# Expert layers: the operands of their sums in two float32r parts, inner rows kept in one of four PSUM banks up to the split, and the middle layer's gates on GpSimd

## The diff under test

The sums take float32r parts too. ScalarE rounds the inner rows to their high part, VectorE subtracts it from the rows for the low part, and a sum is three matmuls (two in l2m). Until that subtraction the inner rows stay in the PSUM bank of their product: Gelu, gate and multiplication write back to it, and in the gated layers the second product goes into the same bank after Silu has read the first. The products run three or four steps ahead of the sums. All weights of a set are split: in l0m by GpSimd, in l1m by ScalarE and GpSimd, in l2m by ScalarE with one rounding copy. GpSimd multiplies by the gates in l1m as well. The split of the tokens is a rounding copy and a subtraction. Around them, the statistics of the context move from l0m to the attention layer before it (CX), and the preparation of the last layer's weights and positions moves from the stretch behind l1m's start to the attention layer before it.

```diff
 EXPERTS = [
     dict(name="l0m", steps=32, group=4, halves=1, gated=False, up=P, wcols=2 * P + 1, gates=32, front=5),
-    dict(name="l1m", steps=8, group=2, halves=2, gated=True, up=4 * P, wcols=6 * P, gates=8, front=4),
-    dict(name="l2m", steps=17, group=2, halves=1, gated=True, up=2 * P, wcols=3 * P, gates=32, front=9),
+    dict(name="l1m", steps=8, group=2, halves=2, gated=True, up=4 * P, wcols=6 * P, gates=8, front=5),
+    dict(name="l2m", steps=17, group=4, halves=1, gated=True, up=2 * P, wcols=3 * P, gates=32, front=8),
 ]
+AHEAD = {"l0m": 3, "l1m": 4, "l2m": 4}
+UP_AHEAD = 3
+BEHIND = {"l0m": 1, "l1m": 2, "l2m": 2}
...
+            pass
...
         shifted = [sb(f"shifted{s}", [P, BANK]) for s in range(2)]
...
         h_all = sb("h_all", [P, 4 * BANK])
+        h_high, h_low = ([h_parts[:, BANK * (2 * n + t):BANK * (2 * n + t) + BANK] for t in range(2)] for n in range(2))
         hT = [h_all[:, BANK * s:BANK * s + BANK] for s in range(4)]
...
         y_high, y_low = parts[:, 0:2048], parts[:, 2048:4096]
-        w_high = [parts[:, 4096 + 1024 * s:4608 + 1024 * s] for s in range(2)]
-        w_low = [parts[:, 4608 + 1024 * s:5120 + 1024 * s] for s in range(2)]
+        def weights_part(n, s, low, lo, hi):
+            if n == "l1m":
+                if lo >= BANK:
+                    at = BANK * s + 2 * P * low - BANK
+                    return w2_parts[:, at + lo:at + hi]
+                at = 4096 + 1024 * s + BANK * low
+            else:
+                at = 4096 + BANK * s + 2 * P * low
+            return parts[:, at + lo:at + hi]
...
+            def gate(M, i, s, c, h):
+                n, q, at = M["name"], step_no(M, i, s, c, h), (c * M["halves"] + h) % 4
+                if n == "l1m" and set_is(M, i, s, 1) and c == h == 0:
+                    pool.wait_ge(gated, CHUNKS * M["halves"])
+                pool.wait_ge(acted, q + 1)
+                if c % 2 == 0 and h == 0:
+                    pool.wait_ge(gate_loaded[s % 2][c // 2], 16 * gate_loads(M, i, s))
+                pool.tensor_tensor(act_sb[at][:, :], gate_rows[n][s % 2][:, BANK * c:BANK * c + BANK], act_sb[at][:, :], ALU.mult)\
+                    .then_inc(gated, 1)
+            def rest_of_weights(M, i, s, lo, hi):
+                at = set_at["l1m"] + s + M["group"] * i
+                if lo == 0:
+                    if set_is(M, i, s, 1):
+                        pool.wait_ge(w_split, at)
+                    pool.wait_ge(w_high_made, at + 1)
+                return pool.tensor_tensor(weights_part("l1m", s, 1, lo, hi), wslot(M, s)[:, lo:hi], weights_part("l1m", s, 0, lo, hi),
+                                          ALU.subtract)
...
+            def first_weights(i, s, beside=None):
+                M, at = EXPERTS[0], set_at["l0m"] + s + EXPERTS[0]["group"] * i
+                if set_is(M, i, s, 2):
+                    pool.wait_ge(w_split, at)
+                pool.wait_ge(w_loaded[s], 16 + 16 * i)
+                high, raw = weights_part("l0m", s, 0, 0, 2 * P), wslot(M, s)[:, 0:2 * P]
+                pool.tensor_tensor(loaded[:, 1:2], loaded[:, 0:1], loaded[:, 0:1], ALU.mult)
+                pool.tensor_copy(high, raw).then_inc(w_high_made, 1)
+                pool.wait_ge(w_high_made, at + 1)
+                pool.tensor_tensor(weights_part("l0m", s, 1, 0, 2 * P), raw, high, ALU.subtract).then_inc(w_split, 1)
...
+            with pool.Fori(1, EXPERTS[0]["steps"] // EXPERTS[0]["group"] - 1) as i:
+                for s in range(4):
+                    first_weights(i, s)
...
+            w3 = W3N[:, :].rearrange("p (n m) -> p n m", m=32)
...
+            def by_steps():
+                pool.wait_ge(in_w3, 16)
+                pool.wait_ge(step("l3.w3_steps"), 1)
+                link(pool.tensor_tensor(w3, w3, wide(W3R[:, :], 36, 32), ALU.mult))
+            def whole_steps():
+                link(pool.tensor_scalar(W3N[:, :], W3N[:, :], MAGIC, MAGIC, ALU.add, ALU.subtract))
+            def in_range():
+                link(pool.tensor_scalar(W3N[:, :], W3N[:, :], 7.0, -8.0, ALU.min, ALU.max))
+            def as_weights():
+                pool.tensor_tensor(w3, w3, wide(W3S[:, :], 36, 32), ALU.mult).then_inc(step("l3.w3"), 1)
             two_layers(pool, "POOL", "l1x", attention(LAYERS[2]), "l1f", attention(LAYERS[3]),
-                       ahead={("l1f", 2): lambda: later_tokens("l1f")})
+                       ahead={("l1f", 2): lambda: later_tokens("l1f")},
+                       after={("l1f", 2): places, ("l1f", B - 3): by_steps, ("l1f", B - 2): whole_steps, ("l1f", B - 1): in_range,
+                              ("l1f", B): as_weights})
...
+            def gate_l1m(i, s, c, h):
+                M = EXPERTS[1]
+                if set_is(M, i, s, 0):
+                    return
+                gate(M, i, s, c, h)
+                after_it = later(M, i, s, c, h, CHUNKS * M["halves"])
+                if after_it and (c, h) == (2, 0):
+                    rest_of_weights(M, after_it[0], after_it[1], 0, BANK)
+                if after_it and (c, h) == (2, 1):
+                    rest_of_weights(M, after_it[0], after_it[1], BANK, BANK + 2 * P).then_inc(w_split, 1)
+            def gate_l2m(i, s, c, h):
+                if not set_is(EXPERTS[2], i, s, 0):
+                    gate(EXPERTS[2], i, s, c, h)
...
+            sets(pool, EXPERTS[1], gate_l1m)
...
-            M = EXPERTS[2]
-            def gate(i, s, c, h):
-                if set_is(M, i, s, 0):
-                    return
-                q, cols = step_no(M, i, s, c, h), slice(BANK * c, BANK * c + BANK)
-                pool.wait_ge(acted, q + 1)
-                if c % 2 == 0:
-                    pool.wait_ge(gate_loaded[s % 2][c // 2], 16 * gate_loads(M, i, s))
-                pool.tensor_tensor(act_sb[c][:, :], gate_rows["l2m"][s % 2][:, cols], act_sb[c][:, :], ALU.mult).then_inc(gated, 1)
-            sets(pool, M, gate)
+            sets(pool, EXPERTS[2], gate_l2m)
...
                     if M["gated"]:
-                        act.wait_ge(h_made, q - 3 - CHUNKS)
-                        act.activation(act_sb[at][:, :], hid_bank[(c * H + h) % 2][:, :], ACT.Silu).then_inc(acted, 1)
+                        act.wait_ge(whole, q - 3 - CHUNKS)
+                        act.activation(act_sb[at][:, :], hid_bank[at][:, :], ACT.Silu).then_inc(acted, 1)
                     else:
-                        if not set_is(M, i, s, 0):
-                            act.wait_ge(sum_done, q - 3)
-                        act.activation(hT[at][:, :], hid_bank[at][:, :], ACT.Gelu,
+                        act.activation(hid_bank[at][:, :], hid_bank[at][:, :], ACT.Gelu,
                                        bias=wslot(M, s)[:, 2 * P:2 * P + 1]).then_inc(acted, 1)
...
+                    behind = later(M, i, s, c, h, -BEHIND[n])
+                    if behind:
+                        round_step(*behind)
+                    prepare(i, s, c, h)
+                    if H > 1 and set_is(M, i, s, -1):
+                        take(c * H + h - 5)
...
+                def round_step(i, s, c, h):
+                    q, at = step_no(M, i, s, c, h), c * H + h
+                    if n == "l0m" and set_is(M, i, s, 0):
+                        act.wait_ge(acted, q + 1)
+                    else:
+                        act.wait_ge(whole, q + 1 - CHUNKS)
+                    if not (n == "l0m" and set_is(M, i, s, 0) and at < 2):
+                        act.wait_ge(sum_done, q - 1)
+                    act.activation(h_high[at % 2], hid_bank[at % 4][:, :], ACT.Copy).then_inc(h_rounded, 1)
...
+                def prepare(i, s, c, h):
+                    if n == "l1m" and (c, h) == (2, 0):
+                        to = later(M, i, s, c, h, CHUNKS * H)
+                        if to:
+                            ti, ts = to[0], to[1]
+                            act.wait_ge(w_loaded[ts], 16 * (8 + 1) + 16 * ti)
+                            if not set_is(M, i, s, 0):
+                                act.wait_ge(sum_done, step_no(M, i, s, 0, 0))
+                            act.activation(weights_part(n, ts, 0, 0, BANK), wslot(M, ts)[:, 0:BANK], ACT.Copy)
+                            act.activation(weights_part(n, ts, 0, BANK, BANK + 2 * P), wslot(M, ts)[:, BANK:BANK + 2 * P], ACT.Copy)\
+                                .then_inc(w_high_made, 1)
+                    if n == "l2m" and c == 0:
+                        to = later(M, i, s, c, h, CHUNKS)
+                        if to:
+                            ti, ts = to[0], to[1]
+                            if set_is(M, i, s, 0):
+                                act.wait_ge(w_split, set_at[n] + 1)
+                            act.wait_ge(w_loaded[ts], 16 * (13 if ts < 2 else 9) + 16 * ti)
+                            act.activation(weights_part(n, ts, 0, 0, 3 * P), wraw[ts][:, :], ACT.Copy).then_inc(w_split, 1)
...
-                for at in (CHUNKS * H - 2, CHUNKS * H - 1):
```

(174 more changed lines are left out.)

173 lines of the change are left out of this document (90 added, 83 removed).

## The program it belongs to

```python
# l0m: 31 routed experts and a shared one, 128 inner features, Gelu
shared = jax.nn.gelu(an @ sh_w1 + sh_b1, approximate=False) @ sh_w2 + sh_b2
...
h = jax.nn.gelu(jnp.einsum('bsd,edh->besh', an, re_w1) + re_b1[None, :, None, :], approximate=False)
routed = jnp.einsum('bse,besh,ehd->bsd', gates, h, re_w2) + jnp.einsum('bse,ed->bsd', gates, re_b2)
return shared + routed + an + attn_out

# l1m: 8 experts, 256 inner features, two of them per token
for e in range(E):
    w1 = w13[e, :FFN]
    w3 = w13[e, FFN:]
    g = jax.nn.silu(h @ w1.T) * (h @ w3.T)
    out = out + jnp.einsum('tf,hf->th', g, w2[e]) * wfull[:, e:e + 1]

# l2m: 32 experts of 64 inner features (bfloat16 weights), four per token, with a capacity, and a shared one
h = jax.nn.silu(jnp.einsum('ecd,edi->eci', xe, W1)) * jnp.einsum('ecd,edi->eci', xe, W3)
ye = jnp.einsum('eci,eid->ecd', h, W2)
...
out = out + jax.nn.silu(X @ sw1.T) * (X @ sw3.T) @ sw2.T
```

## Where the time went without the edit

| | |
|---|---|
| time, median of 3 runs | 1435.8 us (1435.15 to 1435.86) |
| profiled execution: its time, its span | 1436.13 us, 1434.3 us |
| TensorE matmuls busy | 1261.2 us (88%) |
| VectorE busy | 947.2 us (66%) |
| ScalarE busy | 734.1 us (51%) |
| GpSimd busy | 463.3 us (32%) |
| chain that ended last, by engine | PE 62%, ACT 15%, DVE 12%, issue 6% |
| mean granted clock of TensorE | 0.964 |

### One profiled run, no edit

The page is one execution under the profiler, slowest core; times in us unless marked ns, Lnnn a source line. Parts: engine busy times, 40 slices in busy tenths (PEclk is TensorE's granted clock), DMA queues, the critical chain, the costliest instruction groups (busy, mean ns, idle before and its releaser), DMA issues.

```text
span 1434.3 us, 29451 instructions
## 1 busy us (share of the span) xinstructions
PE 1261.2 (88%) x9750; PEld 909.9 (63%) x9750; DVE 947.2 (66%) x2187; ACT 734.1 (51%) x2129; POOL 463.3 (32%) x520
## 2 busy tenths in 40 slices
PE   4989899999989999997989999988996999998834
PEld 3767677777864666656777777765664566666513
DVE  3766766766767555566767656667767786556687
ACT  3566455655643444445777677752221233335584
POOL 6600376666635000024222333212004116774100
PEclk9999999999999999999999999999998899999977
DMA  8000000000003555530000000002223017550001
GB/s 282 9 7 23 1 2 1 0 0 0 1 2 133 189 189 195 186 127 23 1 0 1 2 1 0 0 1 72 80 81 121 0 33 183 162 165 6 0 0 30
DMA packets 37440, 82.91 MB, mean 58 GB/s; under 512 B 5074, under 2 KB 18514, under 8 KB 37236
## 3 DMA queue, kind: packets, MB, share of 16 engines
q1 hardware_dynamic: 37364, 81.94, 18.4%
HBM read 80.27 MB, written 1.64 MB: 57 GB/s over the span
## 4 chain that ended last, share of the span: by engine, by line
PE 62%; ACT 15%; DVE 12%; issue 6%; SPq 2%; DMA 1%; POOL 1%; ACTq 0%; DVEq 0%; POOLq 0%
PE score_bank L1448 15%; ACT h_all L943 10%; PE f_bank L1481 7%; PE score_bank L1310 5%; PE f_bank L1227 5%; PE turn_bank L1326 4%; PE turn_bank L1481 4%; PE out_bank L1481 4%; PE out_bank L1366 3%; PE out_bank L1335 2%; PE score_bank L1301 2%; SPq L534 2%; DVE top_score L1774 1%; PE out_bank L1375 1%; DVE work L1786 1%
## 5 line engine op out<-in xcount | busy, mean ns | idle before, releaser
L1448 PE MATMUL score_bank<-parts 128*128 128x512 f32 x1040 | 389.8, 497 | 2.3 <-ACT work L1041 1.5
L943 ACT ACTIVATE h_all<-score_bank,top_score 128x128 f32<-128x128 f32 x896 | 281.8, 401 | 114.7 <-DVE top_score L1774 114.6
L1448 PEld LDWEIGHTS score_bank<-parts 128*128 128x128 f32 x1040 | 198.3, 192 | 152.5 <-issue 116.2
L1774 DVE TENSOR_REDUCE top_score<-score_bank 128x4 f32<-128x512 f32 x224 | 143.1, 681 | 134.6 <-PE score_bank L1310 134.6
L1481 PE MATMUL f_bank<-h_all,wset 128*128 128x512 f32 x260 | 137.0, 609 | 21.0 <-DVE h_all L1975 15.2
L1036 ACT ACTIVATE h_all<-score_bank,wset 128x512 f32<-128x512 f32 x128 | 87.8, 687 | 118.7 <-PE score_bank L1448 118.6
L1963 DVE TENSOR_TENSOR h_all<-work,h_all 128x512 f32<-128x512 f32 x124 | 91.1, 737 | 85.1 <-ACT h_all L1036 85.1
L1326 PE MATMUL turn_bank<-CF,h_all 128*128 128x128 f32 x512 | 82.0, 283 | 38.8 <-DVE work L1786 21.2
L708 POOL TENSOR_TENSOR small<-small,half_neg 128x4 f32<-128x4 f32 (+4 forms) x25 | 37.6, 1508 | 211.9 <-DVE small L1749 96.9
L1326 PEld LDWEIGHTS turn_bank<-CF,h_all 128*128 128x128 f32 x512 | 55.7, 142 | 65.3 <-ACT h_all L943 21.7
L1032 ACT ACTIVATE rope_c<-score_bank 128x512 f32<-128x512 f32 x66 | 39.4, 598 | 108.1 <-PE score_bank L1448 95.0
(11 more groups left out here) (394 smaller groups left out, 2592.2 us busy)
## 6 DMA issues: line engine op xcount, KB each, us to landing
work<-gates_l0m SPq DMA_DIRECT2D x62, 512.0 KB, 3.7
W0X<-gates_l2m SPq DMA_DIRECT2D x32, 256.0 KB, 3.8
CTX<-gates_l2m SPq DMA_DIRECT2D x32, 256.0 KB, 3.8
wset<-in_l0m SPq DMA_DIRECT2D x32, 128.5 KB, 3.5
W0X<-gates_l1m SPq DMA_DIRECT2D x8, 512.0 KB, 3.7
wset<-in_l1m SPq DMA_DIRECT2D x8, 384.0 KB, 3.1
CTX<-gates_l1m SPq DMA_DIRECT2D x6, 512.0 KB, 3.6
big<-in_w0f SPq DMA_DIRECT2D x4, 512.0 KB, 8.0
```

Of the source, the lines that this page charges most:

```text
L943: last = act.activation(held[c][:, P * m:P * m + P], score_bank[c][:, P * m:P * m + P], ACT.Exp, bias=top_score[c][:, m:m + 1], **sums)
L1448: last = pe_.matmul(bk[:, :], wt[s % 2][:, col:col + P], y[:, x], start=(part == 0), stop=(part == len(parts_of) - 1))
L1774: dve.tensor_reduce(top_score[c][:, :], split(score_bank[c][:, :], HEADS), AX_X, ALU.max, negate=True)\
```

## On the chip

Run time went down by 3.8%.

The changed kernel takes 1378.9 us in the median of four executions (1375.4 to 1384.3) against 1435.5 us: a ratio of 0.9615, 95% interval 0.9594 to 0.9637, so 56.6 us less. The profiled execution took 1384.3 us, the longest of the four, with a span of 1382.5 us.

What follows compares the result with a forecast made beforehand. TensorE was taken to bound the expert layers before the change, with other engines limiting the gain after. Savings of 19, 14 and 21 us made 54, less about 7 given back: 1389 us predicted, range 1364 to 1422.

Steps and rivals of the forecast that it cites:

- TensorE bound the expert layers, and a sum in parts is cheaper than one in plain float32: Expert layers before the change: TensorE sets the period; a part product costs 0.22 us, a plain float32 sum 0.89 us.
- its floor for TensorE, 1.33 and 2.00 us: First and middle expert layers after the change: the least time per step that TensorE's part products allow, 1.33 and 2.00 us.
- VectorE would bind the first layer, with 1.38 us of operations per step: First expert layer: 1.38 us of VectorE against 1.33 us of TensorE; step estimated at 1.41 us, saving 19 us.
- The middle layer would save 14 us: Middle expert layer: the step falls from 2.22 us to TensorE's 2.00 us over 64 steps, saving 14 us.
- The last layer would take 1.47 us per step, through the gate, and save 21 us: Last expert layer: ScalarE, VectorE, GpSimd and banks held through the gate keep the step at 1.47 us, saving 21 us.
- Fills, drains and moved work would cost 7 us: Around the expert layers: deeper pipeline fills and drains, plus statistics and weight scaling moved into attention layers, give back about 7 us.
- The way to be slower, a hand-over of 1.8 us per step: First and last expert layers: longer engine hand-over with four banks sets a 1.8 us period; 1460 us, chance of slower 0.08.

## Looking back

### Why the prediction's total held while its terms missed

The forecast was 1389 us (1364 to 1422); measured were 1378.9 us, a ratio of 0.9615 (0.9594 to 0.9637). The main cause is the one it named: the sums became cheaper on TensorE, the engine that bound the expert layers. Their steady steps are 0.16, 0.15 and 0.25 us shorter, which over 128, 64 and 68 steps is an estimated 47 us. A second cause it did not see: the change also removed a stall in the middle layer, worth about 17 us there and 14 us on the kernel.

- **TensorE bound the expert layers, and a sum in parts is cheaper than one in plain float32.** This held. In the first expert layer sums started every 1.56 us before and every 1.39 us after. With that layer's sums alone put back to plain float32 (weights split by GpSimd, four banks and the greater distance as after) they started every 1.55 us, that layer took 17.9 us more, and the kernel 1394.2 us, though VectorE had half its work there. In the middle layer, one part product of each sum left out took the step from 2.09 to 1.85 us, again TensorE's price. In the last layer no run put the sums back, so there the cause is argued from the same price. The forecast had 0.22 us for a part product and 0.89 us for a plain sum. Measured were 0.232 us (six make 1.39, nine 2.09) and 0.85 to 0.86 us (1.55 or 1.56 less three part products). So its floor for TensorE, 1.33 and 2.00 us, was 0.06 and 0.09 us too low. The Trainium skill's "FP8 and Floating Point Precision", section "TensorE Precision Notes", has true float32 as four passes through the array; here a plain sum costs about 3.7 times a part product, near that.

- **VectorE would bind the first layer, with 1.38 us of operations per step.** This step failed; that its number (1.41) came near the measured 1.39 is luck. With one part product of each sum left out, that layer's steps fell to 1.20 us, with all of VectorE's work still there. VectorE then starts one operation 0.60 us after another, although each is shown as 0.69 us. So its two operations need no more than 1.20 us, and 1.39 us is TensorE's six part products. Adding up shown durations made the wrong engine the bottleneck.

- **The middle layer would save 14 us.** It saved 31.3. The steady step went from 2.24 to 2.09 us (2.00 forecast), about 9 us. What the forecast missed was a stall near that layer's end in the kernel before: five steps that together took 18.9 us too long. There the load of the last layer's weights came late, and GpSimd's work on them held VectorE up. Moving that load and that work alone into the attention layer ahead took the kernel from 1432.8 to 1418.4 us and the middle layer from 163.0 to 145.9 us. Moving only the load took 6.1 us off the layer (and the kernel from 1431.6 to 1429.8 us); what stayed are VectorE's operations, which took up to 4.2 us each beside GpSimd's, and TensorE's clock behind them. After 8.10 us of waiting for VectorE, TensorE was busy through a step of 4.43 us at a granted clock of 0.50 (1.2 GHz); at 1.00 a step takes 2.24 us. The stretch was open to see: TensorE was busy for 26.3 of 40 us, and its granted clock, 1.00 in the layer's middle, was 0.79 there. The prediction took one undisturbed period for the whole layer. It had this move in the diff, and counted it as a cost only.

- **The last layer would take 1.47 us per step, through the gate, and save 21 us.** It saved 13.1. The mean of its middle steps was 1.53 us, and GpSimd's wait for the first broadcast gates made its third step 5.1 us long. Two kernels with other sums in the earlier layers, but the same last layer, had 3.84 and 3.69 us there, and 104.4 and 104.0 us for the layer in place of 106.9, so 13.1 is at the low end. The gate, GpSimd's multiplication, is not the reason for 1.53: on half the columns it took 0.73 us in place of 1.3, and the mean stayed at 1.528 us. TensorE's six part products would allow 1.39 us, which every other step reaches. In the others, of about 1.65 us, the trace shows TensorE held up: the weight load of the next product waits 0.41 to 0.55 us, mostly for VectorE's subtraction, which frees that product's bank, against 0.08 to 0.18 us in the short ones. Why that wait is long in every second step stays open. Putting VectorE's subtraction ahead of its multiplication there made the steps 1.96 us, by a new ring of waits.

- **Fills, drains and moved work would cost 7 us.** In the profiled execution they cost 17.3 us, of which 10.9 lie between the first layer's last sum and the middle layer's first one: about 3 at the drain, 3 at the end of the attention layers, 4 in the middle layer's fill. At the second of these places the moved work meets VectorE again: an operation on 12 elements per partition took 3.73 us while GpSimd worked on the weights, and its like took 0.17 us right after. The timeline of the kernel after:

```profile
925.01 4.11 POOL L988 TENSOR_SCALAR W1X<-W1X 128x1152 f32<-128x1152 f32 x1
925.06 3.73 DVE L1907 SCALAR_TENSOR_TENSOR small<-small 128x12 f32<-128x12 f32 x1
...
929.03 0.17 DVE L1911 SCALAR_TENSOR_TENSOR small<-small 128x12 f32<-128x12 f32 x1
```

- **The way to be slower, a hand-over of 1.8 us per step.** It did not come about with the order of the change. It was near: the last layer with VectorE's two operations exchanged had 1.96 us per step, and the kernel took 1405.8 us.

The terms missed by 6, 17 and 8 us in the three layers and by 10 us around them, with signs that nearly cancel. That is luck, and it, not the terms, put the total within about 10 us.

### What to carry to other kernels

Read a layer's period over the whole layer before multiplying it by the number of steps: a dip in TensorE's busy share in one slice can be worth more than the change in the steady step. Take an engine's floor from the distance of starts where it runs without a gap, not from the sum of shown durations. Put GpSimd's long operations on SBUF where VectorE has nothing on the path, or VectorE pays for them with its own.

### What the runs showed of the hardware

VectorE's operations with two SBUF operands and its casts lasted about as long as the GpSimd operation that had started just before them, with ends within 0.4 us of each other: a cast of 128x512 took 3.24 us, a subtraction of 128x512 4.23 us, and an operation on 128x12 3.73 us, while a multiplication with a PSUM operand took its usual 0.69 us in the same stretch. The Trainium skill's "SBUF — State Buffer", section "Who interferes with whom", says that a VectorE instruction with two SBUF inputs contends with a GpSimd instruction that reads SBUF, and that casts can enter modes in which whoever issues first gets the port pair shared with GpSimd for the whole instruction and the other fully blocks. The traces agree: the GpSimd operation started first each time, by 0.05 to 0.23 us.

TensorE's granted clock fell to 0.50 (1.2 GHz) in the middle layer's stall before the change, in which it stood idle for 5.64 and 8.10 us at a time, and the step behind the longer wait took 4.43 us in place of 2.24.

Plain float32 matmuls of 512 columns are shown as two instructions with 1.02 us for the pair, and cost 0.85 to 0.86 us of TensorE's period; a float32r part product costs 0.232 us when each has its own weight load.
